# Graph quantile aggregation on 8 cores: the 48 widest columns in three ragged groups, compared by VectorE

**Profiler page.** One profiled execution on the slowest core, in us unless ns is written; L12 is line 12 of the kernel. 1 busy time (PEld: TensorE's weight loads), 2 busy tenths in 40 slices (PEclk: granted clock), 3 DMA queues, 4 the chain that ended last, 5 costly groups with the idle time before them and its releaser, 6 DMA issues.

```text
span 198.7 us, 4645 instructions; the slowest of 8 cores (196.1 to 198.7 us)
## 1 busy us (share of the span) xinstructions
PE 136.9 (69%) x1666; PEld 100.2 (50%) x1666; DVE 165.6 (83%) x758; ACT 78.3 (39%) x186; POOL 78.6 (40%) x145
## 2 busy tenths in 40 slices
PE   3177997599579999226295999828995598655420
PEld 1044664265557778125195656715684477525310
DVE  3299999757799979999499998999999999998400
ACT  2025769997576474100020116800393048113010
POOL 7731000072052999997540003300019208062473
PEclk9958999969999999955579799985999789696555
DMA  7895000000000000001100000000000000000000
GB/s 183 258 330 154 3 2 0 0 3 2 7 3 3 2 3 3 0 7 23 26 5 0 3 0 2 3 0 0 0 5 0 0 3 2 3 2 0 7 26 20
DMA packets 3337, 5.43 MB, mean 27 GB/s; under 512 B 1904, under 2 KB 2032, under 8 KB 3312
## 3 DMA queue, kind: packets, MB, share of 16 engines
q1 hardware_dynamic: 2208, 2.49, 4.6%
q10 hardware_dynamic: 592, 2.10, 3.4%
q0 software_dynamic: 512, 0.53, 1.0%
HBM read 4.85 MB, written 0.26 MB: 26 GB/s over the span
## 4 chain that ended last, share of the span: by engine, by line
DVE 60%; PE 18%; POOL 9%; issue 6%; ACT 4%; DVEq 1%; POOLq 0%; ACTq 0%
DVE early L791 16%; DVE adj_in L763 12%; DVE edge_t L771 7%; DVE early L832 7%; DVE found L827 5%; PE pair L975 5%; POOL out L527 4%; PE pair L972 3%; PE pair L1127 3%; DVE perm L646 2%; DVE found L850 2%; DVE edge_t L763 2%; ACT edge_t L1249 1%; PE pair L1163 1%; PE pair L950 1%
## 5 line engine op out<-in xcount | busy, mean ns | idle before, releaser
L1127 PE MATMUL pair<-adj_in,feat_hi 128*64 128x320 f16 (+10 forms) x208 | 34.9, 349 | 12.2 <-DVE adj_in L763 8.1
L791 DVE TENSOR_TENSOR early<-early 128x120 f32<-128x120 f32 (+12 forms) x130 | 36.2, 338 | 0.8
L1127 PE MATMUL pair<-adj_in,feat_lo 128*64 128x320 f16 (+10 forms) x208 | 34.7, 346 | 1.4 <-issue 1.4
L482 POOL TENSOR_TENSOR early<-early,coef 128x120 f32<-128x120 f32 (+10 forms) x17 | 9.1, 564 | 58.5 <-DVEq L795 49.8
L1036 PE MATMUL pair<-perm,key 128*128 128x320 f16 (+3 forms) x256 | 28.1, 263 | 0.1
L763 DVE TENSOR_SCALAR adj_in<-key_t 128x192 f16<-128x192 f16 (+7 forms) x107 | 25.6, 321 | 0.0
L1127 PEld LDWEIGHTS pair<-adj_in,feat_hi 128*64 128x64 f16 x208 | 16.5, 132 | 16.5 <-DVE adj_in L763 8.3
L1036 PEld LDWEIGHTS pair<-perm,key 128*128 128x128 f16 x256 | 21.4, 98 | 5.0 <-issue 1.5
L1333 ACT COPY early<-pair 128x480 f32<-128x480 f32 (+13 forms) x19 | 8.6, 455 | 37.9 <-PE pair L1127 21.5
L832 DVE MATCH_REPLACE8 early<-found,early 128x139 f32<-128x139 f32 (+18 forms) x107 | 19.5, 193 | 1.8 <-issue 1.8
L1127 PEld LDWEIGHTS pair<-adj_in,feat_lo 128*64 128x64 f16 x208 | 16.5, 133 | 5.6 <-issue 2.5
(11 more groups left out here) (156 smaller groups left out, 294.1 us busy)
## 6 DMA issues: line engine op xcount, KB each, us to landing
adj_in<-in_adj SPq DMA_DIRECT2D x4, 512.0 KB, 8.7
adj_in<-in_adj ACTq DMA_DIRECT2D x4, 512.0 KB, 12.8
x_in<-in_x SPq DMA_DIRECT2D x1, 256.0 KB, 16.2
x_in<-in_x,node_at POOLq DMA_INDIRECT x8
out<-centred,node_at POOLq DMA_INDIRECT x8
w<-in_L_gnn_W SPq DMA_DIRECT2D x3, 32.0 KB, 8.4
bias<-in_L_gnn_b SPq DMA_DIRECT2D x1, 32.0 KB, 6.6
mask_u<-in_nodemask ACTq DMA_DIRECT2D x1, 1.0 KB
```

What stands on the lines that cost most here:

```text
L791: step.did(dve.tensor_tensor(slots_of(side(k, to), c.cols, piece, by), slots_of(side(k, a), c.cols, piece), slots_of(side(k, b), c.cols, p ...
L1127: last = pe.matmul(gather_ps[i % 2][h * C:(h + 1) * C, own_cols:n], part[:, t, :], source[:, t, h, :], start=t == 0 and part is feat_hi an ...
```

**Starting point.**

| | before |
|---|---|
| time, median of 3 runs (lowest to highest) | 201.16 us (200.69 to 202.44) |
| profiled execution, its own time | 200.41 us |
| its span, slowest core | 198.7 us |
| spans of the 8 cores | 196.1 to 198.7 us |
| VectorE busy | 165.6 us (83%) |
| TensorE busy | 136.9 us (69%) |
| GpSimd busy | 78.6 us (40%) |
| ScalarE busy | 78.3 us (39%) |
| chain of waits, shares of the span | VectorE 60%, TensorE 18%, GpSimd 9%, issue 6%, ScalarE 4% |

**Reference program.**

```python
h = jnp.maximum(_layernorm(x, axis=-1), 0.0)          # x: 8 x 1024 x 64
# per node i: neighbours of i, less those dropped by rank (both directions)
rem = neigh & (sk > 1) & (rank % sk == sk - 1) & mask[:, :, None]
rem = rem | jnp.swapaxes(rem, 1, 2)
nd = jnp.where(rem, 0.0, adj_) > 0
vals = jnp.where(nd[..., None], h[:, None, :, :], jnp.inf)
s = jnp.sort(vals, axis=2)                             # per node and channel
nv = nd.sum(2)
for tau, w in zip((0.25, 0.5, 0.75), (0.25, 0.5, 0.25)):
    pos = tau * jnp.maximum(nv - 1, 0)
    lo, hi = floor(pos), ceil(pos)
    agg += w * (s[lo] + (pos - lo) * (s[hi] - s[lo]))
y = relu((h + agg) @ W1 + b1) @ W2 + b2
return x + y * mask[..., None]
```

**Change tried.** The nine MAX8 classes become three groups: columns 0 to 5 (wide), 6 to 19 (middle) and 20 to 47 (narrow). A group is one gather of 450, 451 or 512 columns: each slot number holds only the columns that have room for it. Wide and middle are compared by VectorE with one `tensor_tensor` a block (8 in all), narrow with one `tensor_scalar` a slot; GpSimd subtracts nothing. The MAX8 rounds of all 48 columns come from one list that is planned when the program is built, and are weighed in two multiplications and eight sums. The 464 other columns are divided a little differently. GpSimd makes the slot patterns with 8 iotas at the start and no longer clears `found`.

```diff
-CLASSES = ((0, 1, 152), (1, 2, 96), (2, 3, 72), (3, 4, 64), (4, 7, 54), (7, 12, 42), (12, 24, 31), (24, 32, 23),
-           (32, 48, 21), (48, 88, 16), (88, 208, 12), (208, 320, 8), (320, 448, 6), (448, 512, 4))
+CLASSES = ((48, 84, 16), (84, 200, 12), (200, 312, 8), (312, 432, 6), (432, 512, 4))
+MIDDLE, NARROW, WIDE = 0, 1, 2
+GROUPS = ((6, 20, ((1, 27, 14), (27, 34, 9), (34, 42, 3))),
+          (20, 48, ((1, 16, 28), (16, 17, 27), (17, 18, 21), (18, 19, 15), (19, 20, 10), (20, 22, 8), (22, 23, 3))),
+          (0, 6, ((1, 45, 6), (45, 56, 5), (56, 71, 3), (71, 89, 2), (89, 139, 1))))
+BY_PAIRS = (MIDDLE, WIDE)
+TOP_ORDER = (NARROW, MIDDLE, WIDE)
+RELEASES = {NARROW: 0, MIDDLE: 700, WIDE: 4000}
+RANGES = ((0, 48), (48, 200), (200, 312), (312, 432), (432, 512))
+TOP_UNTIL = (9000, 13000, 17000, 21000, 24000, 28000)
...
+def top_plan():
+    length = lambda j, finds: (60 if finds else 128) + COLUMN_SLOTS[j] / 0.96
+    steps = {j: 2 * passes_of(j) - 1 for j in range(BY_TOP8)}
+    done, ready, now, plan = dict.fromkeys(steps, 0), {j: RELEASES[GROUP_OF[j]] for j in steps}, 0, []
+    urgent = lambda j: (j < 4, j >= 11, sum(length(j, n % 2 == 0) + 113 for n in range(done[j], steps[j])))
+    while any(done[j] < steps[j] for j in steps):
...
-ITEMS = [("own", 0), *rows(1, 0, 2), ("counts", 0), *gathers(8), *rows(1, 2, 3), *gathers(7), *gathers(6), *rows(1, 3, 5),
-         *coefficients(8), *rows(1, 5, 6), *coefficients(7), *rows(1, 6, 7), *coefficients(6), *rows(1, 7), ("nodes", 0), ("counts", 1),
-         *mixed(gathers(*LARGE, 9), coefficients(*LARGE)), *mixed(gathers(10), coefficients(9)), *mixed(rows(2), coefficients(10)),
-         ("counts", 2), *gathers(11), *rows(3), ("counts", 3), *mixed(gathers(12), coefficients(11)), *rows(4), ("counts", 4),
-         *gathers(13), *coefficients(12, 13)]
+ITEMS = [("own", 0), *rows(1, 0, 2), ("counts", 0), *gathers(TOP), *rows(1, 2), ("counts", 1), *gathers(0), ("nodes", 0),
+         *mixed(rows(2), coefficients(0)), *mixed(gathers(1), coefficients(TOP)), ("counts", 2), *coefficients(1),
+         *rows(3), *gathers(2), ("counts", 3), *rows(4), *coefficients(2), *gathers(3), ("counts", 4), *coefficients(3),
+         *gathers(4), *coefficients(4)]
...  gpsimd
+            for (g, s0), at in PATTERN_AT.items():
+                n, s1 = next((n, s1) for s, s1, n in GROUPS[g][2] if s == s0)
+                pool.iota(slot_i[:, at:at + (s1 - s0) * n], [[1, s1 - s0], [0, n]], base=s0, channel_multiplier=0).then_inc(counts_made, 1)
-            pool.memset(found[:, :], 0.0).then_inc(found_cleared, 1)
-            pool.wait_ge(onehot_made, BY_TOP8 - BY_POOL)
-            for n, i in enumerate(POOL_CHUNKS):
...
-                pool.tensor_tensor(homes[i].rearrange("p (t j s) -> p t j s", t=2 * TILES, j=c.cols),
-                                   bc(key_t[:, :, :, c.first:c.end].rearrange("p t h j -> p (t h) j").unsqueeze(3), shape),
-                                   bc(slot_key[:, 0:c.slots - 1].unsqueeze(1).unsqueeze(1), shape), ALU.subtract).then_inc(slots_apart, 1)
...  vector
+            def group_one_hots(g):
+                first, end, blocks = GROUPS[g]
+                i = TOP_CHUNK[g]
+                dve.wait_ge(sorted_copied, TILES)
+                to, at = homes[i].rearrange("p (q n) -> p q n", q=2 * TILES), 0
+                keys_of = lambda n: key_t[:, :, :, first:first + n].rearrange("p t h j -> p (t h) j")
+                for s0, s1, n in blocks:
+                    if g in BY_PAIRS:
+                        shape = [P, 2 * TILES, s1 - s0, n]
+                        numbers = slot_key[:, PATTERN_AT[g, s0]:PATTERN_AT[g, s0] + (s1 - s0) * n].rearrange("p (s j) -> p s j", j=n)
+                        made = dve.tensor_tensor(to[:, :, at:at + (s1 - s0) * n].rearrange("p q (s j) -> p q s j", j=n),
+                                                 bc(keys_of(n).unsqueeze(2), shape), bc(numbers.unsqueeze(1), shape), ALU.is_equal)
+                    else:
+                        for s in range(s0, s1):
+                            made = dve.tensor_scalar(to[:, :, at + (s - s0) * n:at + (s - s0 + 1) * n], keys_of(n), s - 0.5, None,
+                                                     ALU.is_equal)
+                    at += (s1 - s0) * n
+                made.then_inc(onehot_made, 1)
-            def wide_one_hots(chunks):
-                for n in chunks:
-                    dve.wait_ge(slots_apart, n + 1)
-                    dve.tensor_scalar(homes[POOL_CHUNKS[n]], homes[POOL_CHUNKS[n]], 0.0, None, ALU.is_equal)\
-                        .then_inc(wide_made, 1)
...
+            def weigh(parts):
+                columns = [j for a, b in parts for j in range(a, b)]
+                first, end = FOUND_AT[columns[0]], FOUND_AT[columns[-1]] + 8 * passes_of(columns[-1])
+                dve.wait_ge(dve_step, max(found_at[j] for j in columns))
+                dve.wait_ge(coef_copied, LAST_COEF[TOP] + 1)
+                step.link(dve.tensor_tensor(found[:, first:end], found[:, first:end], coef[:, first:end], ALU.mult))
+                for a, b in parts:
+                    step.did(dve.tensor_reduce(agg[:, a:b], found[:, FOUND_AT[a]:FOUND_AT[a] + (b - a) * 8 * passes_of(a)]
+                                               .rearrange("p (j s) -> p j s", j=b - a), AX.X, ALU.add))
...
-            for k in (8, 7, 6):
-                make_one_hots(LAST_CHUNK[k], MOST_SLOTS)
+            for g in TOP_ORDER:
+                group_one_hots(g)
             counts_hot(0)
-            top8(top8_rounds([8]))
-            wide_one_hots(range(4))
-            make_one_hots(LAST_CHUNK[9] - 1, MOST_SLOTS)
-            wide_one_hots(range(4, 5))
-            make_one_hots(LAST_CHUNK[9], MOST_SLOTS)
-            wide_one_hots(range(5, len(POOL_CHUNKS)))
-            top8(top8_rounds([7, 6]))
+            top8(TOP_UNTIL[0])
+            make_one_hots(LAST_CHUNK[0], MOST_SLOTS)
+            top8(TOP_UNTIL[1])
             counts_hot(1)
...
-            sort(13, 0)
-            top8(large, LARGE_UNTIL[3])
+            sort(4, 0)
+            top8(TOP_PLAN[-1][0])
+            weigh(EVEN_COLUMNS[:6])
             finish_earlier()
-            top8(large)
+            weigh(EVEN_COLUMNS[6:])
```

More of the change, by code:

```diff
@@ L76, in __init__ @@
         self.cols = self.end - self.first
-        self.top8, self.by_pool = index < BY_TOP8, index < BY_POOL
         self.weighed = slots_weighed(self.slots)
-        if self.top8:
-            self.weighed = 8 * passes_of(self.first)
-            assert all(COLUMN_SLOTS[j] <= self.slots for j in range(self.first, self.end))
         self.range = next(i for i, (a, b) in enumerate(RANGES) if a <= self.first and self.end <= b)
[L84 to L94, removed]
+        self.own_first = index not in OWN_BY_PERM
+        skipped = int(self.own_first)
+        self.chunks = [(a + skipped, b + skipped) for a, b in even(self.slots - skipped, BANK // self.cols)]
+        self.coef_chunks = even(self.weighed, BANK // self.cols)
+        self.stages, self.side = network(self.slots)
+        self.most = int(2 * sum(self.side[0:self.weighed]) > self.weighed)
 def even(total, most):
@@ L193 @@
 for _j in range(HALF):
-    _room = COLUMN_SLOTS[_j] if _j < len(COLUMN_SLOTS) else next(c.slots for c in KLASS if c.first <= _j < c.end)
+    _room = COLUMN_SLOTS[_j] if _j < BY_TOP8 else next(c.slots for c in KLASS if c.first <= _j < c.end)
     if not ROOMS or _room != ROOMS[-1][1]:
         ROOMS.append((_j, _room))
-CHUNKS = [(k, a, b) for k in GATHERED for a, b in KLASS[k].chunks]
-COEFS = [(k, a, b) for k in GATHERED for a, b in KLASS[k].coef_chunks]
+TOP = -1
+CHUNKS = [(TOP, g, 0) for g in TOP_ORDER] + [(c.index, a, b) for c in KLASS for a, b in c.chunks]
@@ L200 @@
+TOP_COEFS = ((11, 26), (26, 48), (0, 4), (4, 11))
+COEFS = ([(0, a, b) for a, b in KLASS[0].coef_chunks] + [(TOP, a, b) for a, b in TOP_COEFS]
+         + [(c.index, a, b) for c in KLASS[1:] for a, b in c.coef_chunks])
 LAST_CHUNK = {k: i for i, (k, _, _) in enumerate(CHUNKS)}
 LAST_COEF = {k: i for i, (k, _, _) in enumerate(COEFS)}
[L202 to L205, removed]
@@ L206 @@
-WORK = sum(c.slots * c.cols for c in KLASS)
-COEF = sum(c.weighed * c.cols for c in KLASS)
+TOP_CHUNK = {g: i for i, g in enumerate(TOP_ORDER)}
+FOUND_AT, FOUND = {}, 0
+for _a, _b in ((0, 4), (11, 48), (4, 11)):
+    for _j in range(_a, _b):
+        FOUND_AT[_j] = FOUND
+        FOUND += 8 * passes_of(_j)
+EVEN_COLUMNS = ((0, 1), (1, 2), (2, 3), (3, 4), (11, 26), (26, 48), (4, 6), (6, 11))
+assert all(passes_of(j) == passes_of(a) for a, b in EVEN_COLUMNS for j in range(a, b))
+GROUP_WIDTH = [sum((s1 - s0) * n for s0, s1, n in blocks) for _, _, blocks in GROUPS]
@@ new lines @@
+STRIDE = [COLUMN_SLOTS[first] for first, _, _ in GROUPS]
+assert all(sum(s0 <= s < s1 and j - first < n for s0, s1, n in blocks) == 1
+           for first, end, blocks in GROUPS for j in range(first, end) for s in range(1, COLUMN_SLOTS[j]))
```

(161 more changed lines are left out.)

85 lines of the change are left out of this document (36 added, 49 removed).

**Predicted.** The prediction took VectorE to be the chain from about 50 to 175 us. One-hots minus 10, weighing minus 3 and waits plus 5 summed to minus 8, or 193 us, range 186 to 199.

**Effect.**

| | before | after |
|---|---|---|
| time, median (lowest to highest) | 200.94 us (200.69 to 202.44) | 187.37 us (186.84 to 188.16) |
| ratio of the times, 95% interval | | 0.93 (0.918 to 0.942): 13.6 us faster |
| profiled execution, its own time | 200.41 us | 187.39 us |
| its span, slowest core | 198.7 us (core 5) | 185.6 us (core 3) |
| VectorE, GpSimd busy | 165.6, 78.6 us | 147.7, 71.6 us |

Page after: sort network (L835), MAX8 (L865) and replacements (L867), one-hots of the narrow classes (L814). The last column is idle time before a group, with what ended most of it.

A forecast was written before the change was run, and what follows sets the result against it.

The forecast's parts named there:

- The contention (some 13 of 15 us): VectorE's zero comparisons of the four widest classes, 15.0 us: some 13 us is contention with GpSimd's subtractions that the change ends.
- One-hots, minus 10: VectorE's one-hots of the 48 columns: 27 us becomes 17 us, minus 10 us.
- The old side: VectorE's one-hots of the 48 columns in the kernel before: 27 us in all.
- The new side: One-hots after the change: 22 scalar comparisons, some 5 us, plus 14,400 float16 tensor_tensor elements, 12 us; 17 us together.
- The lower bound: The new tensor_tensor comparisons at the 1,024-element float16 addition's rate, 0.60 us: 8.5 us for 14,400 elements.
- Weighing, minus 3: Weighing after the MAX8 rounds: two dense multiplications replace nine, one of them 1.14 us; minus 3 us.
- Waits, plus 5: Three gathers in a row ahead of the rest of rows(1), 7.6, 6.7 and 6.7 us, make MAX8 wait: plus 5 us.
- The term for the start: At the kernel's start, GpSimd's iotas against the cleared `found`: nothing or plus 1 us.
- The scenario of 204 us: Comparisons at float32 rate or below (18 us or more), three gathers 40 us at half clock, delaying MAX8 and rows(1): 204 us.

**Why the prediction was right, and where its terms were off.**

The prediction gave 193 us (186 to 199), and the kernel went from 200.94 to 187.37 us. The direction and the engine that sets the time were right: VectorE was the chain from 54 to 175 us, and its work there fell. Each of the three terms was too small: minus 10, minus 3 and plus 5 measured minus 13.3, minus 5.8 and plus 7.9. That the time still lies inside the range is partly luck: a stall that stood in no term held it up, and without that stall the changed kernel took 178.73 us, below the range.

**Main cause.** VectorE's one-hots of the 48 widest columns fell from 27.2 to 13.9 us, and 5.8 us of weighing (the found values times their coefficients, and the sums) left the path; 7.9 us of this were given back in waits. The one-hots got cheaper in two ways. First, VectorE's comparisons no longer stand behind GpSimd. With GpSimd's subtractions put back into a tile that nobody reads, the changed kernel took 207.3 us, and its 30 comparisons 30.1 instead of 13.9 us. Second, the ragged groups are cheaper to compare: 22 scalar comparisons (3.78 us) replace 72 (10.4 us), and tensor_tensor with columns innermost runs at 0.70 ns an element against 1.10 with slots innermost. That second part is the larger one. With VectorE's own comparison in the old layout alone, the kernel before took 199.22 us, and 197.18 against 200.41 us once GpSimd's eight indirect loads were left out of both; the comparisons had shrunk by 3.7 us of the 13.3. The other 9.6 us and the weighing are read from the traces; no run makes the grouping alone. The sum fits: without the loads, from the first comparison to the end of the last sort, VectorE was busy 112.2 us in that kernel and 96.6 us in the changed one.

**The contention (some 13 of 15 us).** The prediction read 13 of the 15 us that VectorE spent on the four widest classes as GpSimd's subtractions holding it up. Right as a mechanism. In the kernel before GpSimd had its four differences ready at 76.3 us, and VectorE finished comparing them at 87.2 us, with the end of GpSimd's last subtraction. It wasn't most of the gain, though, since what replaces the blocked comparison costs almost as much (13.05 against 16.8 us) if it is written naively.

**One-hots, minus 10.** The old side was right, 27 against 27.2 us. The new side was mis-sized: 17 forecast, 13.9 measured. The eight tensor_tensor took 10.1 us (12 forecast, between 8.5 and 18), the 22 scalar ones 3.8 us (5 forecast). The lower bound was misread: 0.60 us is the float16 addition's piece of the chain of waits; the instruction itself takes 0.68 us, which gives 9.6 us and not 8.5.

**Weighing, minus 3.** It is minus 5.8 on the path. I counted nine multiplications against two, and not where they stand: all of the new weighing (1.57 + 1.95 us) comes after the last sort, beside GpSimd's last sums and TensorE's layers. It is done by 174.5 us, and VectorE then waits 2.5 us for the second half of the layers.

**Waits, plus 5.** This step failed in its place; that it came out near, at plus 7.9, is luck. I expected the MAX8 rounds to wait for the three gathers in a row, 21 us by my sum. I had taken a row of 32 matmuls in 2.63 us for the 176-column class, but the timeline gives its width as 360: the matmuls for the two halves of the nodes run in pairs, and the estimate doubled each gather (in the changed kernel 32 matmuls of 464 columns take 3.17 us). The three gathers took 9.7 us, and MAX8 waited 1.7 us. The loss was one wait of 10.5 us for the gathers of the second class behind the 48 columns (columns 84 to 199). GpSimd loads each node's own row of x for the residual, in eight indirect loads. In the kernel before they ran beside MAX8 rounds, and the gathers that TensorE made then weren't what VectorE waited for. Now they fall on gathers that the sort network waits for, and on cores 0 to 3 TensorE comes nearly to a stand. Without the loads the changed kernel took 178.73 us, 8.6 us less; with them moved to 129 us it took 183.62 us. The kernel before without them took 200.41 us, within 0.4% of itself. So without the loads the change would be worth some 21.5 us (an estimate from the ratios), and 13.6 arrive.

The term for the start (GpSimd's new iotas against the tile it no longer clears, nothing to plus 1 us) held: the first comparison begins at 53.5 against 54.0 us. The scenario of 204 us (comparisons at the float32 rate, three gathers of 40 us at half clock) didn't come: the eight tensor_tensor ran at 0.70 ns an element on average against 1.25, and the three gathers took 9.7 us.

What stays open: what in the loads makes TensorE's gaps, and why they show on the cores of one die only, 0 to 3 in the changed kernel and 4 to 7 in the kernel before. How much of the gain the order of the MAX8 list carries was not run; in the traces the rounds cost the same (18.1 + 19.5 before, 18.6 + 19.6 us after).

**What to carry to other kernels.**

Don't split an elementwise job between GpSimd and VectorE if they would run at the same time: look whether an instruction of one ends with the other's. When you pull it back to one engine, lay it out anew, with real runs innermost and few instructions; here that was worth more than the end of the contention (9.6 against 3.7 us of VectorE's comparisons). After a gain, look at what the freed time now collides with: the same eight small loads cost 0.8 us in one place and 8.6 us in another.

**What the runs showed of the hardware.**

**GpSimd and VectorE shut each other out, in both directions.** A 448-element tensor_scalar took 270 ns alone and 1,386 ns on average beside GpSimd's subtractions. In the changed kernel GpSimd is the loser: its first indirect load takes 11.2 us beside VectorE's sort network and comparisons, against 1.18 us before, where it stood beside comparisons alone, and a 240-element sum takes 4.68 us against 0.72.

```profile
87.57 11.17 POOL L541 DMA_INDIRECT x_in<-in_x,node_at  x1 [20.23 <-ACT key_t L1331]
99.01 0.98 POOL L541 DMA_INDIRECT x_in<-in_x,node_at  x1 [0.27 <-issue]
```

MAX8 is untouched: 16 took 1.34 us beside the subtractions, 84 ns each, and 1.35 us in the kernel before once GpSimd subtracted nothing. The Trainium skill, page "SBUF — State Buffer", section "Who interferes with whom", says that a tensor_scalar in a two-port mode and any GpSimd work exclude each other for a whole instruction, and that a VectorE instruction with one input outside those modes doesn't contend. The traces agree: 270 against 1,386 ns for the first, 84 ns for MAX8.

**The innermost run sets tensor_tensor's rate.** Comparing 2,416 elements with the key repeated along the innermost axis took 2.67 us (1.10 ns each); 5,824 elements with 14 columns innermost took 3.19 us (0.55 ns each). In the run with the spare subtractions, once GpSimd was through, 4,224 elements with 6 columns innermost took 2.35 us (0.56 ns each), 576 with 2 columns 0.45 us (0.79) and 800 with one column 0.98 us (1.22); in the changed kernel, beside short GpSimd operations, these three took 2.79, 0.88 and 1.16 us. The Trainium skill, page "VectorE: DVE Perf Modes", section "What auto-detection actually checks", says that the engine takes its mode of two elements a cycle if every tensor is 16-bit with a step of one, and that tensor_tensor reaches no faster mode. The factor of two between 1.10 and 0.55 ns agrees.

**TensorE can starve beside small indirect loads.** On core 3 of the changed kernel it issued one or two matmuls, then stood 0.2 to 1.6 us, 6.2 us in all, from 100.6 us until the last of the loads had landed (GpSimd took up its next work at 108.9 us, TensorE at 109.4 us). Cores 0 to 2 lost 4.3 to 4.6 us so, cores 4 to 7 nothing; in the kernel before it was cores 4 to 7 that lost 4.0 to 6.2 us, and cores 0 to 3 nothing. Its granted clock in 100 to 110 us was 0.66 on core 3, so it also fell to the lower of its two levels (1.2 and 2.4 GHz) for part of the stretch, and 1.00 on core 6; behind the gaps, 28 matmuls of 464 columns took 4.92 us on core 3, where 32 took 3.17 us on core 6. The Trainium skill, page "Runtime: NRT & Kernel Launch", section "Instruction fetch mechanics", says that an engine fetches its instructions through a DMA queue of its own, and that going from one block of them to the next is mostly hidden. That fetch is what waits here isn't shown by any run.
